# Routing numbers kept in one region per expert and written during attention, biases added where products are copied out, in a two-layer graph kernel

## The edit

Every expert gets a fixed region of 1280 places in the list in DRAM, so that a token's place is known as soon as the tiles up to its own are routed. The attention phase clears the list, and for each tile computes the rank of each token within its expert (two small matmuls, `rank`), the place (`locate`, VectorE) and writes the numbers with an indirect DMA (`scatter`, GpSimd). Its pipelines are unrolled. The expert phase keeps a shorter chain of operations that gives for each slot tile its expert and its row in the list. GpSimd's `fetch` then does for each slot tile: read its 128 token numbers, gather the rows, read the two biases spread over all 128 partitions. The bias matmuls are gone; VectorE adds the biases when it copies a product out of PSUM (`add_b1`, `take_y`), and ScalarE applies the relu when it copies the transposed hidden tile. Expert 0's weights and slot tile 0 no longer wait for the chain. Longer deleted blocks are left out of the diff; they stand in the kernel above.

```diff
-            pipeline(sp, T, [(load, 0), (store, 5), (load_x, 3)])
+            sp.wait_ge(s_clear, 1)
+            sp.dma_start(g.slot_token_dram[0:X * NP].rearrange("(p s) a -> p (s a)", p=P), no_token[:]).then_inc(s_cleared, 16)
+            pipeline(sp, T, [(load, 0), (store, 5), (load_x, 3)], unrolled=True)
...
+                link(dve.tensor_scalar(g.chosen[:, t, :], ranked[:], best[:, 0:1], None, ALU.is_equal))
+                if (t + 1) * P > N:
+                    dve.tensor_scalar(g.chosen[:, t, :], g.chosen[:, t, :], g.exists[:, t:t + 1], None, ALU.mult).then_inc(s_real, 1)
+                    dve.wait_ge(s_real, 1)
+                if t:
+                    dve.wait_ge(s_rank, t)
+                dve.tensor_tensor(seen[:, (t + 1) % 2, :], seen[:, t % 2, :], g.chosen[:, t, :], ALU.add).then_inc(s_seen, 1)
+            def locate(t, p, m):
+                dve.wait_ge(s_rank, t + 1)
+                link = chain(dve, s_place, t, 4)
+                link(dve.tensor_tensor(place[:], ps_rank, region[:], ALU.add))
+                link(dve.tensor_tensor(place[:], place[:], g.chosen[:, t, :], ALU.mult))
+                link(dve.tensor_reduce(g.slot_f[:, t:t + 1], place[:], AX, ALU.add))
+                link(dve.tensor_tensor(row_written[:, t:t + 1], g.slot_f[:, t:t + 1], beyond[:, t:t + 1], ALU.add))
...
-            pipeline(dve, T, [(diagonal, 0), (finish, 4), (low, 2), (add_sides, 1), (h_lows, 1), (route, 5)])
+            pipeline(dve, T, [(diagonal, 0), (finish, 4), (low, 2), (add_sides, 1), (h_lows, 1), (route, 5), (locate, 6)], unrolled=True)
+            dve.wait_ge(s_rank, T + 1)
+            dve.tensor_copy(g.tokens_of[:], ps_rank).then_inc(s_routing, 1)
...
-            pipeline(pool, T, [(weigh, 0)])
+            def scatter(t, p, m):
+                pool.wait_ge(s_place, 4 * t + 4)
+                pool.indirect_dma_start(g.slot_token_dram, bass.IndirectOffsetOnAxis(row_written[:, t:t + 1], 0),
+                                        g.token_id[:, t:t + 1], None).then_inc(s_scattered, 16)
+            pool.memset(no_token[:], 0).then_inc(s_clear, 1)
+            pool.wait_ge(s_cleared, 16)
+            pipeline(pool, T, [(weigh, 1), (scatter, 6)], unrolled=True)
+            pool.wait_ge(s_scattered, 16 * T)
...
+            def rank(t, p, m):
+                pe.wait_ge(s_seen, t + 1)
+                pe.wait_ge(s_sums, min(2 * t + 14, 2 * T + 1))
+                if t:
+                    pe.wait_ge(s_place, 4 * t - 3)
+                pe.matmul(ps_rank, g.before[:], g.chosen[:, t, :], start=True, stop=False)
+                pe.matmul(ps_rank, g.ones[:], seen[:, t % 2, :], start=False, stop=True).then_inc(s_rank, 1)
+            pipeline(pe, T, [(attend, 3), (gate, 5), (turn, 4), (left, 0), (rank, 6)], unrolled=True)
+            pe.wait_ge(s_place, 4 * T)
+            pe.matmul(ps_rank, g.ones[:], seen[:, T % 2, :], start=True, stop=True).then_inc(s_rank, 1)
...
+            sp.dma_start(w1_t[:, 0], w1[0].rearrange("(k p) m -> p k m", p=P)).then_inc(s_w1[0], 16)
+            sp.dma_start(w2_t[:, 0], w2[0].rearrange("(k p) d -> p k d", p=P)).then_inc(s_w2[0], 16)
             sp.sem_inc(s_hidden, 2)
             sp.sem_inc(s_y, 2)
...
+            sp.wait_ge(s_place, PLACE)
+            pairs = pairs_on(sp)
             load(1, 1, 0)
             with sp.Fori(1, pairs) as i:
                 for p in (0, 1):
                     load(2 * i + p, p, i)
...
-            pool.memset(no_token[:], 0).then_inc(s_clear, 1)
+            def fetch(t, p, m):
+                if isinstance(t, int) and t == 0:
+                    row, expert = 0, 0
+                else:
+                    row = pool.value_load(row_i[0:1, ds(t, 1)], min_val=0, max_val=X * NP - P)
+                    expert = pool.value_load(expert_i[0:1, ds(t, 1)], min_val=0, max_val=X - 1)
+                wait_apart(pool, g.always, s_turn, t + 1)
+                pool.dma_start(tokens[:, p:p + 1], g.slot_token_dram[ds(row, P), :]).then_inc(s_tokens[p], 16)
+                wait_apart(pool, g.always, s_tokens[p], 16 * m + 16)
+                pool.indirect_dma_start(rows[:, p, :], None, g.normed_dram, bass.IndirectOffsetOnAxis(tokens[:, p:p + 1], 0)).then_inc(s_rows[p], 16)
+                wait_apart(pool, g.always, s_biased, t + 1)
+                pool.dma_start(b1_t[:, p, :], b1[ds(expert, 1), :].broadcast_to([P, M])).then_inc(s_b1[p], 16)
+                wait_apart(pool, g.always, s_y_taken, t + 1)
+                pool.dma_start(b2_t[:, p, :], b2[ds(expert, 1), :].broadcast_to([P, D])).then_inc(s_b2[p], 16)
+            fetch(0, 0, 0)
+            pool.wait_ge(s_place, PLACE)
+            pairs = pairs_on(pool)
             pool.memset(unused[:], 0.0).then_inc(s_clear, 1)
...
+            fetch(1, 1, 0)
+            with pool.Fori(1, pairs) as i:
+                for p in (0, 1):
+                    fetch(2 * i + p, p, i)
...
+            link(dve.tensor_scalar(pairs_i[:], pairs_i[:], -(full // 2), 0, ALU.add, ALU.max))
+            def add_b1(t, p, m):
+                wait_apart(dve, g.always, s_hidden, t + 3)
+                wait_apart(dve, g.always, s_b1[p], 16 * m + 16)
+                dve.tensor_tensor(hidden[:, p, :], ps_hidden[:], b1_t[:, p, :], ALU.add).then_inc(s_biased, 1)
             def take_y(t, p, m):
                 dve.wait_ge(s_y, t + 3)
                 dve.wait_ge(s_y_out[p], m * 16 + 16)
-                dve.tensor_copy(y[:, p, :], ps_y[:, p, :]).then_inc(s_y_taken, 1)
-            pairs = dve.value_load(pairs_i[0:1, 0:1], min_val=0, max_val=(S - full) // 2) + full // 2
-            pipeline(dve, S, [(take_hidden_t, 2), (b1_low, 0), (b2_low, 1), (take_y, 2)], pairs)
+                dve.wait_ge(s_b2[p], m * 16 + 16)
+                dve.tensor_tensor(y[:, p, :], ps_y[:, p, :], b2_t[:, p, :], ALU.add).then_inc(s_y_taken, 1)
+            link = chain(dve, s_slot, 0, 6)
+            link(dve.tensor_tensor(moved[:], ends[:], n_tiles[:], ALU.subtract))
+            link(dve.scalar_tensor_tensor(moved[:], g.col_id[:, 0:X], -float(NP // P), moved[:], ALU.mult, ALU.add))
+            link(dve.tensor_scalar(moved[:], moved[:], float(P), None, ALU.mult))
+            link(dve.tensor_tensor(move[:], g.chosen[:], moved[:].unsqueeze(1).broadcast_to([P, T, X]), ALU.mult))
+            link(dve.tensor_reduce(moved_by[:], move[:], AX, ALU.add))
+            link(dve.tensor_tensor(g.slot[:], g.slot_f[:], moved_by[:], ALU.add))
+            pairs = pairs_on(dve)
+            pipeline(dve, S, [(add_b1, 1), (take_y, 2)], pairs)
...
-            def relu(t, p, m):
-                act.wait_ge(s_hidden, t + 3)
-                act.activation(hidden[:, p, :], ps_hidden[:], ACT.Relu).then_inc(s_relu, 1)
+            def take_hidden_t(t, p, m):
+                act.wait_ge(s_hidden_t, t + 1)
+                act.activation(hidden_t[:].rearrange("p k c -> p (k c)"), ps_hidden_t[:], ACT.Relu).then_inc(s_hidden_taken, 1)
...
-            pipeline(act, S, [(load_b1, 0), (load_b2, 1), (take_turned, 0), (relu, 1), (store, 3), (b1_high, 0), (b2_high, 1)], pairs)
+            pairs = pairs_on(act)
...
+                pe.wait_ge(s_biased, t + 2)
                 for k in range(K):
-                    last = pe.matmul(ps_hidden[:], rows_t[:, p, k, :], w[:, 0, k, :], start=False, stop=(k == K - 1))
+                    last = pe.matmul(ps_hidden[:], rows_t[:, p, k, :], w[:, 0, k, :], start=(k == 0), stop=(k == K - 1))
                 last.then_inc(s_hidden, 1)
             def turn_hidden(t, p, m):
-                pe.wait_ge(s_relu, t + 2)
+                pe.wait_ge(s_biased, t + 3)
                 pe.wait_ge(s_hidden_taken, t + 1)
                 for k in range(KM):
                     last = pe.transpose(ps_hidden_t[:, k * P:(k + 1) * P], hidden[:, p, k * P:(k + 1) * P], g.ident[:])
...
                 pe.wait_ge(s_w2[p], m * 16 + 16)
                 pe.wait_ge(s_hidden_taken, t + 2)
                 pe.wait_ge(s_y_taken, t + 1)
-                pe.wait_ge(s_b2, t + 2)
                 for a in range(0, D, HALF):
-                    for side in (0, 1):
-                        pe.matmul(ps_y[:, p, a:a + HALF], g.ones_r[0:1, :], b2_t[0:1, p, side, a:a + HALF], start=(side == 0), stop=False)
                     for k in range(KM):
-                        last = pe.matmul(ps_y[:, p, a:a + HALF], hidden_t[:, k, :], w[:, 0, k, a:a + HALF], start=False, stop=(k == KM - 1))
+                        last = pe.matmul(ps_y[:, p, a:a + HALF], hidden_t[:, k, :], w[:, 0, k, a:a + HALF], start=(k == 0), stop=(k == KM - 1))
                 last.then_inc(s_y, 1)
-            pe.sem_inc(s_relu, 1)
-            pe.sem_inc(s_b1, 1)
-            pe.sem_inc(s_b2, 1)
+            pe.sem_inc(s_biased, 2)
             pe.sem_inc(s_hidden_taken, 1)
             pe.sem_inc(s_y_taken, 2)
             pe.wait_ge(s_place, PLACE)
-            pairs = pe.value_load(pairs_i[0:1, 0:1], min_val=0, max_val=(S - full) // 2) + full // 2
```

(153 more changed lines are left out.)

2 lines of the change are left out of this document (removed).

## The computation

```python
x = x + gnn(layernorm(x), W, a, src, dst)            # attention over edges
xn = layernorm(x)                                    # (1250, 1024)
probs = softmax(xn @ w_gate + b_gate)                # 8 experts
route_p, route_idx = max(probs), argmax(probs)
h = relu(einsum('nd,edm->enm', xn, W1) + b1[:, None, :])   # W1 (8, 1024, 512)
y = einsum('enm,emd->end', h, W2) + b2[:, None, :]         # W2 (8, 512, 1024)
x = x + y[route_idx, arange(n)] * route_p[:, None]
```

## Where the time went without the edit

| what | value |
|---|---|
| time, median of 3 runs | 1834.74 us (1832.81 to 1837.08) |
| profiled execution, its own time | 1831.59 us |
| profiled execution, span | 1829.6 us |
| mean granted TensorE clock | 0.883 |
| TensorE busy | 1416.6 us (77%) |
| VectorE busy | 855.4 us (47%) |
| ScalarE busy | 353.5 us (19%) |
| GpSimd busy | 79.1 us (4%) |

### One profiled run, no edit

The page is one execution under the profiler, slowest core; times in us unless marked ns, Lnnn a source line. Parts: engine busy times, 40 slices in busy tenths (PEclk is TensorE's granted clock), DMA queues, the critical chain, the costliest instruction groups (busy, mean ns, idle before and its releaser), DMA issues. The chain is left out here.

```text
span 1829.6 us, 17949 instructions
## 1 busy us (share of the span) xinstructions
PE 1416.6 (77%) x6208; PEld 1089.0 (60%) x6209; DVE 855.4 (47%) x1178; ACT 353.5 (19%) x454; POOL 79.1 (4%) x76
## 2 busy tenths in 40 slices
PE   1888753588971499994897999979968999669618
PEld 0666542477751244442686788857747888569617
DVE  7787711787753022213552422212755444355485
ACT  2111114244330111211211211102002000021200
POOL 2000000111102100001000000000000000000000
PEclk9999875798985699997899999989988999879859
DMA  4000063222314645564762544327246333330002
GB/s 160 23 24 24 9 187 130 66 98 98 118 55 76 213 161 195 196 233 170 262 223 106 186 131 149 127 93 280 98 151 240 140 147 132 120 122 0 1 0 112
DMA packets 83404, 231.36 MB, mean 126 GB/s; under 512 B 8724, under 2 KB 35622, under 8 KB 76058
## 3 DMA queue, kind: packets, MB, share of 16 engines
q1 hardware_dynamic: 77226, 210.37, 32.7%
q0 software_dynamic: 3488, 11.54, 2.0%
q10 hardware_dynamic: 2640, 8.80, 1.2%
HBM read 155.30 MB, written 75.39 MB: 126 GB/s over the span
## 5 line engine op out<-in xcount | busy, mean ns | idle before, releaser
L166 PE MATMUL neighbour_ps_out<-w_sage,neighbour_feat_t 128*128 128x512 f32 x960 | 227.2, 398 | 18.5 <-DVE w_sage L149 16.0
L166 PE MATMUL aggregate_ps_own<-w_sage,aggregate_feat_t 128*128 128x512 f32 x960 | 221.7, 390 | 0.0
L166 PEld LDWEIGHTS neighbour_ps_out<-w_sage,neighbour_feat_t 128*128 128x128 f32 x960 | 183.7, 193 | 58.4 <-issue 15.9
L1637 PE MATMUL aggregate_ps_sum<-neighbours,aggregate_counts 128*128 128x512 f32 x800 | 189.0, 395 | 36.5 <-DVE aggregate_counts_rest L1580 36.5
L166 PEld LDWEIGHTS aggregate_ps_own<-w_sage,aggregate_feat_t 128*128 128x128 f32 x960 | 179.6, 188 | 36.8
L1637 PEld LDWEIGHTS aggregate_ps_sum<-neighbours,aggregate_counts 128*128 128x128 f32 x800 | 153.0, 192 | 69.5 <-DVE aggregate_counts_rest L1580 37.4
L166 PE MATMUL attend_ps_h<-hidden_split,attend_weights 128*128 128x512 f32 x600 | 154.5, 420 | 9.6 <-DVE attend_weights L731 9.6
L166 PEld LDWEIGHTS attend_ps_h<-hidden_split,attend_weights 128*128 128x128 f32 x600 | 121.0, 203 | 39.7 <-DVE attend_weights L731 10.0
L578 PE MATMUL hidden_ps_h<-w_gnn,hidden_normed_t 128*128 128x512 f32 x480 | 132.8, 422 | 0.0
L578 PEld LDWEIGHTS hidden_ps_h<-w_gnn,hidden_normed_t 128*128 128x128 f32 x480 | 91.4, 198 | 20.0
L1592 DVE TENSOR_TENSOR aggregate_work<-aggregate_work,aggregate_ps_own 128x1024 f32<-128x1024 f32 x20 | 24.4, 1221 | 151.7 <-PE aggregate_ps_own L166 151.7
(11 more groups left out here) (280 smaller groups left out, 1684.9 us busy)
## 6 DMA issues: line engine op xcount, KB each, us to landing
expert_w_t<-in_L_ffn_W SPq DMA_DIRECT2D x16, 2048.0 KB, 9.5
aggregate_feat_t<-nodes_t_dram SPq DMA_DIRECT2D x20, 1024.0 KB, 6.4
aggregate_counts_raw<-turned_dram SPq DMA_DIRECT2D x20, 640.0 KB, 3.9
nodes_t_dram<-neighbour_feat_t SPq DMA_DIRECT2D x10, 1024.0 KB
nodes_t_dram<-aggregate_out_t SPq DMA_DIRECT2D x10, 1024.0 KB, 8.4
neighbour_feat_t<-nodes_t_dram SPq DMA_DIRECT2D x10, 1024.0 KB, 4.8
aggregate_work<-in_L_gnn_W_self SPq DMA_DIRECT2D x16, 512.0 KB, 4.5
turned_dram<-graph_counts SPq DMA_DIRECT2D x10, 640.0 KB, 7.4
```

What stands on the lines that cost most here:

```text
L166: last = pe.matmul(out[:, a:b], left(l, k), right(r, k)[:, a:b], start=start and n == 0, stop=stop and n == 2)
L1637: last_mm = pe.matmul(ps_sum[:, a:a + HALF], left[:, j, :], nodes[:, j, r, a:a + HALF], start=start, stop=stop)
```

## On the chip

Run time went up by 5.5%.

The changed kernel takes 1936.14 us (median of 4 runs, 1932.57 to 1937.33) against 1835.2 us (4 runs too): ratio 1.0548, 95% interval 1.0528 to 1.0567. The forecast was 1920 us, 1868 to 1965.

What follows compares the result with a forecast made beforehand. Expert phase bound by 63 us before the first product, then gapless TensorE work, 17.6 us a tile for 12 tiles. Sum: 117 + 13 + 7 - 28 - 24 = +85 us, so 1920 us, between 1868 and 1965.

Steps and rivals of the forecast that it cites:

- The waits: Expert phase, tiles 3 to 11: each waits 13 us for copy-out, numbers and gather; nine times, 117 us lost.
- The other outcome that the forecast named: Expert-phase start: numbers and gather land in 5 us together; 45 us stalls against 64 us gains, about 1820 us; faster 0.05.
- The clock: First products after idling in the expert phase: 8.62 us instead of 7.13, nine times 1.5, or 13 us lost.
- The bias matmuls: Expert-phase products: three pairs of 0.66 us a tile go, 2 us times 12, or 24 us gained.
- The start: Expert phase up to its first product: numbers and chain moved into attention, tile 0 fetched at once; about 28 us gained.
- later attention: End of the attention phase: rank, place and last write make it end 7 us later.

## Looking back

### Why the prediction was right, and which of its terms were mis-sized

The kernel became slower, 1835 to 1936 us, and the reason is the one that was forecast. GpSimd's `fetch` of a tile ends with the load of b2, which waits for VectorE's copy-out of a product (`take_y`) at the end of a step, a step being one tile's worth of TensorE's loop. GpSimd issues its DMAs one after the other (in the step that was followed, it waits 21.71 us ahead of the b2 load and issues the next tile's read 2.3 us after it), so the next tile's numbers and rows are asked for only when TensorE already wants them, and TensorE waits nine times, 139.4 us in all. With the rows of a tile issued ahead of the biases of the tile two before it, and the loads otherwise the same, the kernel took 1775.6 us, 160.6 us less than as changed and 3.2% less than the 1832.5 us that the kernel before took on the same chip. With the gather made to wait for the copy-out, the old kernel took 1939.4 us.

- **The waits: nine of 13 us were forecast, 117 us; the trace has nine of 15.5 us, 139.4 us.** The count was right. The price of one was put together from the copy-out (1.2 us), a read of the numbers at 3.9 us, a gather at 6.3 us and 1.5 us of issues, 13 us together. In the timeline of one step of the changed kernel TensorE is done at 658.4 us; the copy-out ends 0.8 us later, GpSimd issues the b2 load 0.7 us after that, the read of the numbers 2.3 us later, the gather 7.4 us later, and the transposes start after another 4.5 us: 15.7 us. The read was mis-sized: the 3.9 us came from a single read that SyncE issued, while the queues moved 37 GB/s (601 to 605 us); the small reads of the changed kernel are issued by GpSimd, from tile 3 on each shortly after a 2048 KB weight load, and land after a median of 6.7 us. So were the issues, 3.0 us instead of 1.5, of which 2.3 us pass from the b2 load to the read; the gather took less than the 6.3 us. The other outcome that the forecast named, read and gather done in 5 us together and about 1820 us, did not come: in that step they took 11.9 us (7.4 and 4.5).
- **The clock: 13 us were forecast, about 19 us is what the trace shows.** After a wait the transposes take 1.97 us instead of 1.04 us and the first product 7.58 to 8.84 us instead of 7.03 us; over nine tiles 8.4 and 10.9 us. The forecast counted the product alone. The granted clock in the products is 0.79 of full speed instead of 0.99, an average over stretches at 1.2 and at 2.4 GHz: after an idle time of 15.76 us the transposes ran at 0.50 (674.13 to 676.10 us), and from within the first product behind them on it was 1.00 (680 to 691 us). The Trainium skill, page "TensorE: Matmul & The Clock Gate", section "The HAM clock gate", says that the throttled state is the default and that activity releases it; the trace agrees, with 0.50 granted in the 30 us of mostly idle TensorE before the first product and 0.99 in the products of the run without waits.
- **The bias matmuls: 24 us were forecast; without them the products took 28.6 us less** (184.7 us with the rows fetched early, 213.3 us before). A step without waits takes 15.04 us against 17.61 us before, 2.57 us less. Three pairs of 0.66 us are 1.98 us of it; the rest lies in rows beside them, above all the two products, 13.73 us instead of 14.23 us. Why those are shorter was not tried.
- **The start: 28 us of gain less 7 us of later attention, or 21 us, was forecast; the first product came 23.6 us earlier** (601.43 instead of 625.07 us), with attention ending 9.5 us later and the start 33.1 us shorter. Both terms were right in sign and too small, and their errors, 2.5 and 5.1 us, partly cancel. The forecast laid the gain to tile 0's early read and gather; these came, but TensorE turns tile 1 ahead of tile 0's first product, and TensorE stood idle for 9.78 us, until 599.66 us, for tile 1's rows, whose read GpSimd had issued behind tile 0's biases. With the rows issued ahead of the biases that wait was 6.70 us and the first product came at 597.09 us.

The sum by measured terms: 139.4 + 19.3 - 28.6 - 23.6 = +106.5 us, beside the 105.8 us between the two profiled spans. The forecast had +85 us: its losses were 31 us too small (137 instead of 168 us) and its gains 10 us (52 instead of 62 us), so a third of the first error was offset by luck.

Two other readings were tried. That the spread biases crowd the queues: with each bias load cut from 256 and 512 KB to 16 KB the kernel still took 1931.8 us, and the nine waits came to 134.4 us. That reading the numbers tile by tile is too slow by itself: the same reads, issued early, left TensorE without a wait on rows from tile 2 on. What the change meant to bring is all there (28 us at the start and 28.6 us in the products when the rows come early, as the windows of that run show); the order of one queue hid it and cost some 160 us, 158.0 us of them in the products.

### What to carry to other kernels

When loads with different conditions stand in one engine's queue, the one that is free latest sets when the next tile's first load starts; write down, for each wait in the loop body, the step at which it is met, and put loads that are needed early before those that wait late. When a prefetch is merged into one function with a load that waits for the end of a step, its depth falls to that of the last wait, whatever the number of buffers. Price a wait on TensorE with the slower work after it, not only with its length (here 19 us beside 139 us). Take the price of a load from a row with the same transfers around it, not only from one that does the same thing: the read was priced at 3.9 us and took 6.7 us.

### What the runs showed of the hardware that was not expected

- A read of 512 bytes, 4 bytes into each of 128 partitions, landed after a median of 6.7 us between 540 and 940 us, longer than the gather of 512 KB after it (4.6 us). The size of the bias load ahead of it hardly matters: with 16 KB there, the median was 6.5 us in 655 to 875 us, as against 6.7 us. From tile 3 on every read was issued 0.7 to 3.6 us after a 2048 KB weight load, and the nearer it was, the longer the read took: 6.1 to 7.1 us at 0.7 to 1.3 us, 5.6 to 5.8 us at 3.6 us. In the run with the rows fetched early, one read of the same size and issuer (599.78 us) landed after 3.8 us, while only GpSimd's own loads moved. That points to the weight loads and not to the issuer or the small pieces alone; one read is no test of it, and none was made. The Trainium skill, page "DMA: Bandwidth & Descriptors", section "Anatomy of one DMA — SWDGE (gpsimd) path", fits 2.0 us plus bytes over 436 KB per us; an estimate by that page is 2.0 us for this read, and the rows here differ, so the measurement decides.
- The length of the wait made no difference to the slow transposes: with the late gather in the old kernel they took 1.97 us after an idle time of 6.17 us, as they did after 15.76 us in the changed kernel, and 1.04 us without one.
